# Seven of the eight factor stores issued ahead of the token scalars' store

### Which function is being tuned?

```python
xn = layernorm(x)                       # 1024 tokens x 512, float32
s  = attn(xn)                           # state-space mixer: 128 heads in 8 groups, chunks, gate, group norm, output projection
g  = silu(ffn(xn))                      # base linear layer plus the two best of eight low-rank experts
x  = x + s * g
```

### What does the change do?

The store of `sT`, with its wait, moves from before the loop over the factor tiles to inside its last turn, just ahead of the last factor tile's store. Nothing else is changed.

```diff
@@ -156,10 +156,11 @@
             sp.dma_start(d["cum"], cum[:, :]).then_inc(stored, 16)
             sp.wait_ge(s_da, 5)
             sp.dma_start(d["cdec"].rearrange("c h -> h c"), cdec[:, :], allow_slow_non_contiguous=True).then_inc(stored, 16)
-            sp.wait_ge(s_T, 6)
-            sp.dma_start(d["sT"].rearrange("g p a -> p g a"),
-                         sT[:, :, :, :, :].rearrange("p g a c h -> p g (a c h)")).then_inc(stored, 16)
             for m in range(NC):
+                if m == NC - 1:
+                    sp.wait_ge(s_T, 6)
+                    sp.dma_start(d["sT"].rearrange("g p a -> p g a"),
+                                 sT[:, :, :, :, :].rearrange("p g a c h -> p g (a c h)")).then_inc(stored, 16)
                 sp.wait_ge(s_f2, m + 1)
                 sp.dma_start(d["g2"][m], ff[:, m, :]).then_inc(stored, 16)
```

### Where does the old version spend its time?

The page is one execution under the profiler, slowest core; times in us unless marked ns, Lnnn a source line. Parts: engine busy times, 40 slices in busy tenths (PEclk is TensorE's granted clock), DMA queues, the critical chain, the costliest instruction groups (busy, mean ns, idle before and its releaser), DMA issues.

```text
span 1709.2 us, 28870 instructions
## 1 busy us (share of the span) xinstructions
PE 1666.9 (98%) x9960; PEld 1385.5 (81%) x9960; DVE 1388.9 (81%) x2283; ACT 1173.7 (69%) x2438; POOL 910.8 (53%) x674
## 2 busy tenths in 40 slices
PE   6899999999999999999999999999999999999978
PEld 6678888888888888888888888888888888888867
DVE  7779995799849997599966999499984999759974
ACT  3269983699638995399836997379953899359960
POOL 2237771477506774177723776057741677227753
PEclk9999999999999999999999999999999999999999
DMA  3343320323212321223113222123212222123213
GB/s 112 111 142 93 93 62 20 130 81 105 51 74 81 93 76 44 99 75 105 51 38 118 93 87 69 39 99 104 81 44 92 82 87 69 38 100 105 69 50 123
DMA packets 78624, 140.57 MB, mean 82 GB/s; under 512 B 18320, under 2 KB 20368, under 8 KB 77328
## 3 DMA queue, kind: packets, MB, share of 16 engines
q1 hardware_dynamic: 78480, 138.73, 25.7%
HBM read 132.41 MB, written 6.30 MB: 81 GB/s over the span
## 4 chain that ended last, share of the span: by engine, by line
PE 83%; issue 3%; POOL 3%; ACT 3%; DVE 2%; DMA 0%; POOLq 0%; SPq 0%; DVEq 0%; ACTq 0%
PE ps L787 42%; PE ps L817 19%; PE ps L869 7%; PE ps L880 6%; PE ps L856 5%; PE ps L843 3%; ACT lm L969 1%; DVE gT_r L1210 1%; ACT lm L979 1%; POOL sqa L704 1%; PE ps L796 1%; PE ps L827 1%; POOL lm L688 1%; POOL th L763 0%; DVE acc L1118 0%
## 5 line engine op out<-in xcount | busy, mean ns | idle before, releaser
L787 PE MATMUL ps<-xnT_hi,wh 128*128 128x512 f32 x1144 | 473.3, 414 | 5.1 <-PEq L46 5.1
L787 PE MATMUL ps<-xnT_hi,wl 128*128 128x512 f32 x1144 | 450.1, 393 | 0.0
L787 PE MATMUL ps<-xnT_lo,wh 128*128 128x512 f32 x1144 | 449.3, 393 | 0.0
L695 POOL TENSOR_TENSOR gT<-y,zb 128x512 f32<-128x512 f32 x128 | 247.4, 1933 | 154.1 <-DVE y L1199 150.8
L969 ACT ACTIVATE lm<-cb,sTg 128x128 f32<-128x128 f32 x1024 | 325.0, 390 | 0.0
L1118 DVE SCALAR_TENSOR_TENSOR acc<-ps,cpar,acc 128x1023 f32<-128x1023 f32 (+2 forms) x216 | 276.8, 1282 | 51.6 <-ACT acc L951 42.5
L680 POOL TENSOR_TENSOR xdl<-xdt,sTg 128x512 f32<-128x512 f32 x128 | 137.1, 1071 | 279.3 <-issue 206.0
L674 POOL TENSOR_TENSOR wl<-wraw,wh 128x512 fp32r<-128x512 f32 x141 | 183.6, 1302 | 152.0 <-ACT wh L944 152.0
L787 PEld LDWEIGHTS ps<-xnT_hi,wh 128*128 128x128 f32 x1144 | 216.0, 189 | 53.6 <-issue 14.9
L787 PEld LDWEIGHTS ps<-xnT_hi,wl 128*128 128x128 f32 x1144 | 215.4, 188 | 49.7
L787 PEld LDWEIGHTS ps<-xnT_lo,wh 128*128 128x128 f32 x1144 | 216.4, 189 | 38.9
(11 more groups left out here) (198 smaller groups left out, 3034.4 us busy)
## 6 DMA issues: line engine op xcount, KB each, us to landing
cb<-cum_rows SPq DMA_DIRECT2D x128, 512.0 KB, 4.0
wraw<-wt_in SPq DMA_DIRECT2D x144, 256.0 KB, 2.6
ow<-owt_in SPq DMA_DIRECT2D x8, 2048.0 KB, 7.6
xin<-x_in SPq DMA_DIRECT2D x8, 256.0 KB, 4.7
ffn_factor<-ff SPq DMA_DIRECT2D x8, 256.0 KB, 4.6
xc<-ffn_factor SPq DMA_DIRECT2D x8, 256.0 KB, 2.9
xc<-x_in SPq DMA_DIRECT2D x8, 256.0 KB, 3.3
out<-th SPq DMA_DIRECT2D x8, 256.0 KB, 2.0
```

The lines of the kernel that those rows point to most:

```text
L695: did(pool.tensor_tensor(gT[:, p, sl(h)], y[:, h, :], zb[:, p % 2, sl(h)], ALU.mult), gated)
L787: mm = pe.matmul(bank(proj_bank(n, h)), wt[:, n % 3, k * P:(k + 1) * P], xt[:, k, sl(h)], start=i == 0, stop=i == 3 * KT - 1)
```

### What were the times without the change?

| | |
|---|---|
| time, median of 3 runs | 1709.88 us (1708.6 to 1711.58) |
| profiled execution: time, span | 1710.94 us, 1709.2 us |
| PE busy, share of the span | 1666.9 us, 98% |
| DVE, ACT, POOL busy | 81%, 69%, 53% |
| mean granted clock of TensorE | 0.994 |
| DMA | 140.57 MB, mean 82 GB/s |

### Did it help?

About level: a run takes 0.24% less time than it did.

The changed kernel took 1705.99 us (median of 14 runs, 1704.86 to 1707.88) against 1709.97 us before (14 runs): ratio 0.9976, 95% interval 0.9968 to 0.9984, so 2.7 to 5.5 us faster. Its profiled execution has a span of 1703.9 us. Every comparison here uses executions in the fast state alone; among the experiments two slow ones (1853.16 us, and 2781.76 us of the kernel before) are left out.

The account below looks back on a forecast made before the run. SyncE's issuing of stores was taken to bound the end of the first part, with TensorE last after the change; starting the next part 4.7 us earlier gave 1709.9 - 4.7 = 1705.2 us, range 1703.0 to 1708.3 us.

Parts of the forecast that it names:

- SyncE's stream ends the first part: End of the first part: SyncE issues eight factor stores until 82.54 us, over 1 us each; the next part begins only behind that.
- about 1 us for the last one: SyncE's queue: one factor store left behind the scalars' store takes about 1 us, so SyncE is through at about 75.5 us.
- TensorE is last then: End of the first part: TensorE ends its work at 77.86 us, so the next part starts near 78.3 us, 4.7 us earlier.
- Nothing for the clock: Second part's first projection: TensorE's shorter pause may speed it, but ScalarE and VectorE hold the chain, so nothing is counted.
- The way named as strongest against the forecast: SyncE's queue: stores held up behind the chunk-decay store, SyncE again ends near 82.5 us, time 1709.9 us; within 0.2%: 0.20.
- they land before GpSimd has cleared its buffer: Start of the second part: stores should have landed by the end of GpSimd's 3.51 us clearing, near 81.8 us.
- the shift passes whole to the end: From the second part's start to the kernel's end: the 4.7 us earlier start was expected to be kept whole.

### Why was the prediction right, and what it had left out?

**The cause.** The kernel became 3.98 us faster in the median (interval 2.7 to 5.5 us) because seven factor tiles, 1.84 MB, are handed to the DMA engines in a stretch in which these had been idle, and no longer in one burst with the token scalars at 73.8 us. Before, the DMA engines are shown at 0 GB/s from 62.5 to 74 us and then ran full at about 380 GB/s; SyncE wasn't through with issuing its last store until 82.54 us, and all engines waited for it. With the change 1.58 MB have moved by 74 us, SyncE is through at 74.57 us, and the second part starts 4.29 us behind the scalars' store instead of 9.15 us.

**SyncE's stream ends the first part.** The prediction said that eight stores issued behind the scalars' store, at over 1 us each, hold the start of the second part, and this was right. With three of them moved ahead the remaining five took 5.67 us and the start came 2.67 us earlier; with seven moved, 4.86 us (forecast 4.7 us). The place in SyncE's queue isn't what makes them slow: with the scalars' store put on ScalarE's queue at the same moment, the eight still took 8.23 us to issue (8.34 us before), at 375 GB/s, and the start came only 0.52 us earlier. In the changed kernel a factor store takes 0.32 to 0.40 us to issue; the prediction allowed about 1 us for the last one, which mattered for nothing, since TensorE ends later.

**TensorE is last then.** The prediction put the new end at TensorE's 77.86 us plus 0.4 us, 78.3 us; measured, 77.87 us with a pause of 0.32 us, after SyncE had waited 3.1 us for TensorE. Eighteen extra matmuls at the end of TensorE's first part cost nothing in the kernel before (ratio 1.0005) and 4.12 us at that point in the changed one, whose time went back to that of before (ratio 1.0003).

**Nothing for the clock.** The prediction counted no gain for TensorE's clock, which before is granted at half (0.50, 1.2 GHz) behind TensorE's 5.12 us pause at the end of the first part and is 1.00 (2.4 GHz) there after the change. That held: with the pause filled by those matmuls in the kernel before, the clock was 1.00 there, ScalarE's first pass over the next projected tile (`acc`) began 8.19 us behind the start (8.18 us before), and the load of the second group's output weights came 227.94 us behind the scalars' store (227.90 us before).

**The chunk-decay store.** The way named as strongest against the forecast was that the factor stores stick behind that small strided store. Half of it happens: the 4 KB store takes 10.9 us to land, the DMA engines are busy at only 76 and 29 GB/s in the two stretches behind it, and the factor stores land 4.7 to 10.0 us after their issue. The rate rises to 300 GB/s in the stretch in which the small store lands (60.75 + 10.9 = 71.65 us); that it is what slows them is read from this order, and no run leaves it out. But their issue isn't held (0.32 us each), and by 74 us most of the bytes are out, so SyncE's end doesn't suffer.

**What was left out: the bytes behind the issue.** The prediction treated the stores as a matter of SyncE's issue time, and of the data it asked only that they land before GpSimd has cleared its buffer, near 81.8 us. They did: the last thing that SyncE waited for there was the clearing, for 1.1 us. It didn't ask what the stores' data in flight does to the next weight load in the same queue. One run shows that this is the other half of the mechanism. With all nine stores at the old moment but the large one last, the second part started 3.59 us earlier, but the load of the second group's output weights, a mark some 220 us later, came only 0.48 us earlier, and the time didn't change (ratio 0.9999): the first weight load then took 8.04 us to land, and ScalarE and VectorE stood behind it. In the changed kernel the same load landed in 4.83 us (3.17 us before), and its cast ended 0.32 us before ScalarE's next function could start anyway, where that slack had been 1.99 us. The forecast that the shift passes whole to the end held (4.84 of 4.86 us at that mark), but with only 0.3 us to spare, in a place that it hadn't looked at: that part was luck. With three stores moved ahead that cast came 5.54 us behind the start instead of 4.83 us, and 2.18 of 2.67 us were kept.

**The time.** 1705.2 us was forecast, 1705.99 us measured. In the profiled pair the last store of the kernel is issued 5.29 us earlier (1701.43 against 1706.72 us), 5.09 us when both are counted from the scalars' store; the medians show 3.98 us, and the 4.86 us of the start lies within their interval. Single runs of one kernel scatter over some 3 us; in the traces the scalars' store alone is issued anywhere from 72.0 to 73.8 us, ahead of anything that was changed.

Left open: why a factor store takes about 1.2 us to issue with the large store in flight. The DMA rate of 380 GB/s would pass its 262 kB in 0.69 us, and with the large store issued last it took 0.56 us at that rate.

### What carries over to other kernels?

Issue a store when its data is ready, not in a burst at a boundary where every engine waits for the issuing stream: look for a stretch with 0 GB/s ahead of one at the full rate. What counts is when the bytes leave; a burst that was only reordered let the boundary pass 3.59 us earlier but delayed the first load behind it, and one spread over two queues moved the boundary by 0.52 us. After such a change ask which engine is last now: that one caps the gain.

### What did the runs show of the hardware?

Issuing the same 256 KB store cost SyncE 0.32 us by itself, 0.56 us in a row of eight, and 1.03 to 1.13 us on average with the 1.5 MB store in flight, on whichever of the two queues that was. The same 256 KB weight load was cast 3.17, 4.83 and 8.12 us after its issue: in the kernel before, in the changed one, and with the large store issued last. A 4 KB store of single elements took 10.7 to 11.2 us to land, and 1.84 MB of large stores issued behind it moved at 29 to 76 GB/s until about 70 us, though the DMA engines are shown as busy.
